# A graph-attention layer: row tiles on SP and ACT taken out, waits added on POOL, the closing reordered

### What does this kernel compute?

```python
h = jnp.maximum(_layernorm(x, axis=-1), 0.0)
h_edge = ((h[src] + bond) @ W).reshape(-1, H, D)
h_node = (h @ W).reshape(-1, H, D)
el = jnp.einsum('ehd,hd->eh', h_edge, attn_l)
er = jnp.einsum('nhd,hd->nh', h_node, attn_r)
s = el + er[dst]
s = jnp.where(s > 0, s, NEG_SLOPE * s)
smax = jax.ops.segment_max(s, dst, num_segments=N)
ex = jnp.exp(s - smax[dst])
denom = jax.ops.segment_sum(ex, dst, num_segments=N)
alpha = ex / denom[dst]
ft = jax.ops.segment_sum(h_edge * alpha[..., None], dst, num_segments=N)
h = ft.mean(axis=1)
mu, var = h.mean(axis=0), h.var(axis=0)
h = (h - mu) / jnp.sqrt(var + BN_EPS) * bn_gamma + bn_beta
out = x + jax.nn.relu(h)
```

### What was edited?

The row tiles of SP and ACT go, with their tables, buffers and semaphores, so all tiles are gathered by POOL. From chunk 4 on, each quarter's gathers on POOL wait for one thing more. The additions into `acc` are chained by a wait on the instruction in place of a step after each, and the work of the last chunk and of the closing is reordered.

```diff
-SP_TILES = range(4, NCH - 1, 2)
-ACT_TILES = range(5, NCH - 1, 2)
...
         def tiles_of(c, k):
 
             return [(j, g) for g in range(k * GQ, (k + 1) * GQ) for j in range(EPP)
-                    if (c * CG + g) * GROUP + j * P < E
-                    and not ((c in SP_TILES or c in ACT_TILES) and (j, g) == (EPP - 1, CG - 1))]
+                    if (c * CG + g) * GROUP + j * P < E]
...
+LEAD = 4
...
                 if c >= 2:
                     pool.wait_ge(e_ok, NQ * (c - 2) + k + 1)
+                if c >= LEAD:
+                    if k == 0:
+                        pool.wait_ge(p_turned, c - 1)
+                    elif k == 1:
+                        pool.wait_ge(sums_made, 2 * (c - 1))
+                    elif k == 2:
+                        pool.wait_ge(sums_added, 2 * (c - 1))
+                    else:
+                        pool.wait_ge(scores_ok, c)
...
-                load_rows(n, part)
...
-                load_rows(m, 3 if odd_c else 1)
...
                 if last:
-                    make_onehot(c)
                     base = last_base
                     make_e(c, NQ - 2)
+                    make_e(c, NQ - 1)
                     z_block(NZ - 4, z_made, z_ok, zT_made)
-                    make_e(c, NQ - 1)
-                    z_stat(NZ - 5, zT_ok)
...
+                if last:
+                    z_block(NZ - 3, z_made, z_ok, zT_made)
...
-                    z_block(NZ - 3, z_made, z_ok, zT_made)
+                    z_stat(NZ - 4, zT_ok)
+                    z_stat(NZ - 3, zT_ok)
...
                 if c == NCH - 2:
+                    dve.wait_ge(scaled_ok, c + 1)
+                    make_onehot(c + 1)
...
-                step(v.tensor_tensor(at, at, fb_ps.unsqueeze(2), ALU.mult))
-                for g in range(sums_of(c)[-1][1]):
...
-                    step(v.tensor_tensor(at, at, bank[0:F1, w0:w0 + H * WIN].rearrange("p (h w) -> p h w", h=H),
-                                         ALU.add))
...
+                also(v.tensor_tensor(at, at, fb_ps.unsqueeze(2), ALU.mult))
+                for i, (g0, g1) in enumerate(sums_of(c)):
+                    dve.wait_ge(sums_made, 2 * c + i + 1)
+                    for g in range(g0, g1):
...
+                        added = v.tensor_tensor(at, at, bank[0:F1, w0:w0 + H * WIN].rearrange("p (h w) -> p h w", h=H),
+                                                ALU.add)
+                        if i and g == g0:
+                            added.wait_op(sums_added, 2 * c + i, "sem-ge")
+                        else:
+                            added.wait_op(done[0], done[1], "sem-ge")
+                        if g + 1 < g1:
+                            also(added)
+                        else:
+                            added.then_inc(sums_added, 1)
...
                 z_stat(NZ - 2, zT_ok)
-                z_stat(NZ - 1, zT_ok)
+                dve.wait_ge(zT_made, NZ)
+                v.bn_stats(stats[:, (NZ - 1) * BN6 + 3:NZ * BN6 + 3], z_turned(NZ - 1)).then_inc(last_read, 1)
...
+                if c == NCH - 1:
+                    z_block(NZ - 2, z_made, zT_ok, [0])
...
                 if c == NCH - 1:
-                    z_block(NZ - 2, z_made, zT_ok)
+                    z_block(NZ - 2, z_made, zT_ok, [1])
```

More of the change, by code:

```diff
@@ L46 @@
 PRE = NZ - 6
-SP_TILES = range(4, NCH - 1, 2)
-ACT_TILES = range(5, NCH - 1, 2)
-SP_PARTS = (0, 64, 128)
-ACT_PARTS = (0, 48, 64, 112, 128)
-BATCH = 16
 ZIN = NZ - 1
@@ L103, in gnn_kernel @@
         elh = sb("elh", [P, 2, EPP, H, CG])
-        offs = sb("offs", [P, CG + P], i32)
-        sp_tile = sb("sp_tile", [P, 2, FH])
-        act_tile = sb("act_tile", [P, 2, FH])
+        offs = sb("offs", [P, CG], i32)
         raw_mv = sb("raw_mv", [P, 2, EPP, CG])
@@ L247, in gnn_kernel @@
         AFF = [(0, 2), (2, 6), (6, 10), (10, 18), (18, 26), (26, 38), (38, NZ)]
-        OUT = [(0, 6), (6, 14), (14, 22), (22, 30), (30, 38), (38, 46), (46, NZ)]
+        OUT = [(0, 2), (2, 6), (6, 14), (14, 22), (22, 30), (30, 38), (38, 46), (46, NZ)]
         x_in = [sem(f"x_in{i}") for i in range(len(QS))]
@@ L265, in gnn_kernel @@
         offs_ok = sem("offs_ok")
-        sp_rows_in = [sem(f"sp_rows_in{i}") for i in range(4)]
-        act_rows_in = [sem(f"act_rows_in{i}") for i in range(4)]
         own_in = [sem(f"own_in{i}") for i in range(2)]
@@ L324, in gnn_kernel @@
         zT_ok = sem("zT_ok")
+        last_read = sem("last_read")
         bn_step = sem("bn_step")
@@ L395, in far_regs @@
                 skip_runtime_bounds_check_because="src and dst hold numbers of nodes")[1]
-        h_bytes = h_tab.rearrange("n f -> (n f)").bitcast(u8)
         er_bytes = er_tab.bitcast(u8)
@@ L473, in _ @@
             sp.dma_start(offs[0:NCH, 0:CG], base_l.rearrange("(c g) -> c g", g=CG)).then_inc(offs_in, 16)
-            sp.dma_start(offs[0:NCH - 1, CG:CG + P],
-                         bass.AP(src.tensor, CHUNK - P, [[CHUNK, NCH - 1], [1, P]])).then_inc(offs_in, 16)
             load_bond(1)
@@ L493, in load_own @@
                                  er_bytes[bass.ds(n0, WIN * H * 4)].rearrange("(o n) -> o n", o=1)).then_inc(own_in[c % 2], 16)
[L495 to L502, removed]
             sp.wait_ge(ertab_in, 48)
@@ L506, in _ @@
             load_own(0)
-            sp.wait_ge(htab_in, 32)
             for c in range(1, NCH):
@@ L511, in _ @@
                 load_own(c)
-                n, part = divmod(c - (SP_TILES[0] - 2), 2)
-                if 0 <= n < len(SP_TILES):
-                    load_rows(n, part)
                 load_dst(c)
@@ L683, in z_keep @@
                 nc.scalar.activation(zT[:, b, :], z_turned(b), ACT.Copy).then_inc(kept, 1)
[L685 to L694, removed]
             def chunk(c):
@@ L703, in chunk @@
                     z_keep(b, zT_made, zT_ok)
-                m, odd_c = divmod(c - (ACT_TILES[0] - 2), 2)
-                load_rows(m, 3 if odd_c else 1)
                 act.wait_ge(open_diff, c + 1)
@@ L713, in chunk, with root_table @@
                 nc.scalar.activation(pT[:, :], sdif[:, :], ACT.Exp).then_inc(p_ok, 1)
-                load_rows(m + odd_c, 0 if odd_c else 2)
+            def root_table():
+                act.wait_ge(open_all, NCH)
+                nc.scalar.activation(fexp[:, 0:1], ones[0:1, 0:1], ACT.Sqrt).then_inc(root_warm, 1)
             def closing():
@@ L719, in closing @@
                 for b in range(NZ - 3, NZ):
+                    if b == NZ - 1:
+                        root_table()
+                        act.wait_ge(last_read, 1)
                     z_keep(b, zT_made, zT_ok)
@@ L731, in _ @@
                     z_keep(b, r_turned, r_kept)
+                root_table()
             with act.Else():
                 closing()
-            nc.scalar.activation(fexp[:, 0:1], ones[0:1, 0:1], ACT.Sqrt).then_inc(root_warm, 1)
             act.wait_ge(bn_step, 2)
@@ L750, in _, with z_block @@
             mm = nc.tensor.matmul
-            def z_block(b, made, kept):
+            def z_block(b, made, kept, rows=range(NR)):
                 before = [a for a in range(b) if z_bank(a) is z_bank(b)]
-                if before:
+                if before and rows[0] == 0:
                     pe.wait_ge(kept, before[-1] + 1)
-                for r in range(NR):
+                for r in rows:
                     for hd in range(H):
@@ L760, in z_block @@
                                wz[:, hd, :], start=True, stop=True)
-                m.then_inc(made, 1)
+                if rows[-1] == NR - 1:
+                    m.then_inc(made, 1)
             def z_turn(b, read, turned):
@@ L904, in chunk @@
                 if c == NCH - 1:
+                    z_turn(NZ - 3, z_ok, zT_made)
                     pe.wait_ge(zT_ok, NZ - 3)
@@ L925, in closing @@
                 chunk(NCH - 1)
-                z_turn(NZ - 3, z_ok, zT_made)
                 pe.wait_ge(sums_added, SUMS)
@@ L1006, in _ @@
                 step(v.memset(edge[q][:, :, :, F:F1], 1.0))
[L1008 to L1016, removed]
             def make_e(c, k):
@@ L1021, in make_e @@
                 dve.wait_ge(gat_in[q][k], 16 * gathers_upto(c, k))
[L1022 to L1030, removed]
-                dve.wait_ge(bond_turned, NQ * c + k + 1)
[L1032 to L1036, removed]
+                part_h = gat[q][:, :, GQ * k:GQ * (k + 1), :]
+                v.tensor_copy(elh[:, q, :, :, GQ * k:GQ * (k + 1)], part_h[:, :, :, F:FH].rearrange("p j g h -> p j h g")
+                              ).then_inc(elh_ok, 1)
+                dve.wait_ge(bond_turned, NQ * c + k + 1)
+                v.tensor_tensor(edge[q][:, :, GQ * k:GQ * (k + 1), 0:F], part_h[:, :, :, 0:F],
+                                pt[k % 2][:, :].rearrange("p (j g f) -> p j g f", j=EPP, g=GQ), ALU.add).then_inc(e_ok, 1)
             per_row = [[CG, EPP], [1, CG], [0, F]]
@@ L1181, in make_near @@
```

(44 more changed lines are left out.)

### What does the profiler show before the change?

One profiled execution on the slowest core, in us unless ns is written; L12 is line 12 of the kernel. 1 busy time (PEld: TensorE's weight loads), 2 busy tenths in 40 slices (PEclk: granted clock), 3 DMA queues, 4 the chain that ended last, 5 costly groups with the idle time before them and its releaser, 6 DMA issues.

```text
span 1958.3 us, 35024 instructions
## 1 busy us (share of the span) xinstructions
PE 1066.5 (54%) x7218; PEld 750.9 (38%) x7218; DVE 1101.3 (56%) x3454; ACT 120.3 (6%) x243; POOL 1445.7 (74%) x1529
## 2 busy tenths in 40 slices
PE   2646565665564555455545554555465545544556
PEld 2524344443342333333433333343243333433345
DVE  7876656656454555455545554555455545554566
ACT  2420000000000000000000000000000000000002
POOL 7777777777777777777777777777777777777770
PEclk9867767677766677667766776667666766666676
DMA  7323323333232322322232223223322322232214
GB/s 208 94 61 87 70 62 95 63 94 63 63 94 62 95 62 62 95 62 62 69 87 62 62 67 90 62 62 88 69 62 63 86 70 62 62 95 62 61 40 135
DMA packets 82260, 150.20 MB, mean 77 GB/s; under 512 B 40401, under 2 KB 43182, under 8 KB 75518
## 3 DMA queue, kind: packets, MB, share of 16 engines
q0 software_dynamic: 48608, 51.36, 15.5%
q1 hardware_dynamic: 26714, 92.07, 14.2%
q10 hardware_dynamic: 6718, 4.49, 1.7%
HBM read 141.18 MB, written 6.60 MB: 75 GB/s over the span
## 4 chain that ended last, share of the span: by engine, by line
POOL 69%; issue 23%; DVE 3%; PE 3%; DMA 1%; ACT 0%; DVEq 0%; ACTq 0%; SPq 0%
POOL work L567 69%; PE p_s L787 1%; DMA h_tab<-acc 1%; DMA acc<-in_x 1%; PE pt L776 0%; DVE acc L1341 0%; DVE acc L1075 0%; DVE acc L1073 0%; PE p_s L817 0%; PE pt L967 0%; DVE acc L1082 0%; DMA work<-h_tab,srcI 0%; DVE zw L1224 0%; PE po L967 0%; DVE work L1034 0%
## 5 line engine op out<-in xcount | busy, mean ns | idle before, releaser
L567 POOL DMA_INDIRECT work<-h_tab,srcI x1455 | 1382.2, 950 | 446.2 <-issue 446.2
L842 PE MATMUL p_s<-ident,elh 128*32 128x128 f32 x196 | 50.6, 412 | 538.2 <-DVE elh L1029 538.2
L915 PE MATMUL po<-scaled,work 128*65 128x64 f32 x3104 | 279.5, 274 | 85.0 <-issue 81.4
L915 PEld LDWEIGHTS po<-scaled,work 128*65 128x65 f32 x3104 | 274.1, 190 | 96.8 <-issue 96.8
L1029 DVE COPY elh<-work 128x16 f32<-128x16 f32 (+2 forms) x240 | 42.3, 199 | 393.2 <-DMA work<-h_tab,srcI 388.3
L817 PE MATMUL p_s<-work,wpair 128*32 128x256 f32 x784 | 259.8, 505 | 1.6 <-DVEq L989 1.6
L842 PEld LDWEIGHTS p_s<-ident,elh 128*32 128x32 f32 x196 | 25.9, 156 | 564.7 <-DVE elh L1029 560.7
L1341 DVE TENSOR_TENSOR acc<-acc,po 65x64 f32 x776 | 168.4, 217 | 93.8 <-DVE acc L1341 4.2
L808 PE MATMUL pt<-ident,work 128*128 128x128 f32 x784 | 174.1, 364 | 43.2 <-DVE work L1034 43.2
L817 PEld LDWEIGHTS p_s<-work,wpair 128*32 128x32 f32 x784 | 108.7, 145 | 145.7 <-issue 111.9
L808 PEld LDWEIGHTS pt<-ident,work 128*128 128x128 f32 x784 | 122.1, 186 | 77.5 <-DVE work L1034 45.3
(11 more groups left out here) (198 smaller groups left out, 1075.2 us busy)
## 6 DMA issues: line engine op xcount, KB each, us to landing
work<-in_ea_t SPq DMA_DIRECT2D x49, 1024.0 KB
sp_tile<-h_tab SPq DMA_DIRECT2D x2816, 0.3 KB
act_tile<-h_tab ACTq DMA_DIRECT2D x2816, 0.3 KB
ohT_i<-in_dst_n SPq DMA_DIRECT2D x49, 512.0 KB
work<-h_tab,srcI POOLq DMA_INDIRECT x1455
er_run<-er_tab SPq DMA_DIRECT2D x784, 0.2 KB
h_tab<-acc SPq DMA_DIRECT2D x1, 2887.5 KB
work<-in_x SPq DMA_DIRECT2D x1, 2800.0 KB
```

The source lines that it names most:

```text
L567: pool.indirect_dma_start(out=row, out_offset=None, in_=x if c < RAW else h_tab, in_offset=bass.IndirectOffsetOnAxis(ap=srcI[:, c, j, g:g ...
L842: m = mm(sT_ps[:, j * P:(j + 1) * P], elh[:, c % 2, j, :, :].rearrange("p h g -> p (h g)"), ident[:, :], start=False, stop=True, skip_grou ...
L915: m = mm(bank[0:F1, w0:w0 + H * WIN], edge[c % 2][:, j, g, :], scaled[:, j * CG + g, :, :].rearrange("p h w -> p (h w)"), start=(j == 0), ...
```

### How long did it take before?

| | |
|---|---|
| time, median of 3 runs | 1959.26 us (1958.69 to 1959.74) |
| the profiled execution's own time, its span | 1960.07 us, 1958.3 us |
| POOL busy | 1445.7 us (74%) |
| DVE busy | 1101.3 us (56%) |
| PE busy | 1066.5 us (54%), at a mean granted clock of 0.69 |
| ACT busy | 120.3 us (6%) |
| chain that ended last | POOL 69%, issue 23%, DVE 3%, PE 3%, DMA 1% |

### Did it help?

Change in run time: +3.6%.

The changed kernel takes 2028.19 us (median of 8 runs, 2024.88 to 2033.82) against 1959.06 us before (8 runs, 1957.65 to 1959.89): a ratio of 1.0355, 95% interval 1.0344 to 1.0367. That is 69.1 us more, where about 52 were forecast, and outside the range of 2003 to 2021 us. The profiled execution took 2026.92 us, with a span of 2025.2 us, 66.9 us longer than before.

What follows compares the result with a forecast made beforehand. The prediction took POOL's gathers, about 1.25 us each, to bound the kernel from the first gathers to the last chunk. It summed 1959.3 + 55 (44 gathers) - 4 (closing) + 1 (waits) = 2011 us, range 2003 to 2021 us.

Steps and rivals of the forecast that it cites:

- The bound and the 44 gathers: POOL's gathers, first to last chunk: POOL sets the end, so 44 gathers given back at 1.25 us each add 55 us.
- POOL's new waits should already be met: POOL's gather loop: computing keeps up within a 40 us chunk; only issuing 180 more waits costs, 0 to 5 us.
- The closing: Tail of about 45 us behind the last gather: chained additions, reordered z block work and statistics from PSUM return about 4 us.
- The strongest way to the other side: POOL's gathers: without 5632 row loads, or with fewer waits, pitch falls 1.25 to 1.21 us; about 1955 us; faster: 0.06.

### Why was the prediction right in direction and 17 us short?

The main cause: the kernel is bound by POOL's gathers, which follow each other every 1.25 us from 88 us to the last chunk, and the change lengthened that row of gathers in two ways. It gave POOL 44 gathers more (with only the row tiles taken out the kernel took 2013.50 us against 1958.53 us, 55.0 us more), and it made POOL stand still once, for 16.8 us, ahead of chunk 4 (with all new waits taken out of the changed kernel it took 2011.91 us, with only that one left 2027.79 us). The rest of the change, the new closing above all, gave about 1.6 us back. Of the 17 us that the forecast fell short, about 15 are the stall (15.9 measured, 1 put in the sum for the waits) and about 2.4 the closing (4 put in, 1.6 measured).

**The bound and the 44 gathers: right.** The prediction said that POOL sets the end and that each tile given back costs 1.25 us, 55 us in all. Measured alone, this was 55.0 us. The view of the gathers in the kernel before carried it: 950 ns busy, 307 ns of gap with no releaser, and no wait on any other engine. The Trainium skill, in "Perfetto Trace Analysis", section "DMA Optimizations", says that where descriptor generation is the bottleneck, spreading DMAs over the engines that can issue them may help. The runs agree, seen from the other end: giving POOL back the 44 tiles of 1563 that SP and ACT had fetched cost 55.0 us, while a gather went on taking 949 ns (950 before).

**"POOL's new waits should already be met": wrong; this step failed.** The prediction allowed 0 to 5 us, for issuing the waits, and nothing for standing still. The first quarter of chunk 4 now waits until p of chunk 2 (the exponentials of the softmax) has been transposed, or turned, by PE; this wait took 16.8 us, and with it alone the kernel takes as long as with all 180 (2027.79 and 2028.19 us). Behind that stall the other 179 were met, and no issue cost of them is seen; but without it the next would not have been met either, by an estimate of 13 to 14 us from the trace of the kernel without waits. The step was read from a chunk in mid-kernel, near 980 us, where the computing follows the gathers and waits for them; there p is turned about 19 us before POOL needs it. At the start it is the other way round: in the kernel before, POOL opened chunk 4 at 168.1 us, when DVE was about to add the sums of chunk 1, and p of chunk 2 was turned at 188.4 us. Both times stood in the trace of before; their difference of 20 us was there to be read, and the new waits added to the kernel before, with nothing else, cost 22.0 us.

**Why so early a stall is paid in full.** POOL's old waits do not feel that the computing is late: in the changed kernel without the new waits, none of POOL's gaps is put down to DVE or PE for longer than 0.3 us. The lateness is made up behind POOL's back, since there successive p are turned 27 us apart, while a chunk's gathers take 40 us. POOL has no such reserve. Its pitch is 1.25 us whether it is ahead or not, so each microsecond it stands still moves the last gather, and the last gather moves the end. In the traces the last gather ended at 1966.7 us without the new waits and at 1983.1 us with them, 16.4 us later: the whole stall was still there at the end.

**The closing: right in direction, too large.** The new closing, with additions that no longer wait in full for each other, was to return about 4 us; between the kernel with only the row tiles out (2013.50 us) and the changed kernel without waits (2011.91 us) it was 1.6 us. In the two profiled executions, before and after, the time behind the last gather fell by 44.64 - 42.08 = 2.6 us, and in the profiled executions of these other two kernels by 1.3 us. The additions did get faster, 0.97 us for four instead of 1.26, but then DVE waited for PE's sums (0.79 us ahead of the second four). That is one reason why the gain was smaller; how much of the rest each part of the closing gave was not measured.

**The strongest way to the other side did not come.** This rival said that the small row loads of SP and ACT stretch POOL's gathers, and that without them one gather would take 1.21 us and the kernel 1955 us. Without these 5632 loads the busy time of a gather went from 950 to 949 ns, and the pitch stayed at 1.25 us.

### What carries over to other kernels?

When a wait is added to the engine that bounds a loop, check it against the first rounds and not against the steady state: compare the first time that the awaited event happens with the first time that the engine would pass. A producer ahead of its consumers at the start is using its lead, and a wait that takes the lead away costs its whole length if that producer has no slack later. Check every new wait so and not only the worst, since the first to hold can hide the next. When an engine's instructions get shorter, look at once for the one that hands it its inputs, since the gain ends there.

### What did the runs show of the hardware?

Here POOL's gathers were as good as untouched by the small loads of SP and ACT: 5632 loads taken away changed the mean of one gather from 950 to 949 ns. A wait on POOL that is already met cost nothing that can be seen: with 179 of the new waits taken out and the one that held POOL left, the ratio was 1.0354 instead of 1.0355. Whether the stall makes the time less steady stays open: eight runs of the whole change spread over 8.9 us, four without the new waits over 0.7 us, but four with the one wait, and the same stall, over 2.2 us.
